# Local attention: the mask is added by VectorE, the maximum is subtracted by GpSimd, and TensorE has no mask products

### What does this kernel compute?

```python
def local_attention(q, k, v):            # WINDOW = 32, QK_SCALE = 8
    ...
    bk2, bv2 = (look(bk), look(bv))      # each window of 32 queries sees its own keys and the 32 before
    mask = (it < jb) | (it > jb + w) | (jb == -1)
    sim = jnp.einsum('bhwie,bhwje->bhwij', bq, bk2) * QK_SCALE
    sim = jnp.where(mask, -jnp.finfo(sim.dtype).max, sim)
    attn = jax.nn.softmax(sim, -1)
    out = jnp.einsum('bhwij,bhwje->bhwie', attn, bv2)
    return out.reshape(b, h, n, d)

def attn_layer(x, Wqkv, qs, ksc, Wo):
    ...
    q = l2norm(q) * qs
    k = l2norm(k) * ksc
    ...                                  # rotary tables on q and k
    out = local_attention(q, k, v)
    out = out.transpose(0, 2, 1, 3).reshape(b, n, INNER)
    return out @ Wo

for i in range(6):
    x = attn_layer(shift_tokens(x), Wqkv[i], q_scale[i], k_scale[i], Wo[i]) + x
    x = ffn_layer(shift_tokens(x), ln_g[i], ln_b[i], W1[i], b1[i], W2[i], b2[i]) + x
```

### Which lines change?

The masks stay in f32 and their copy to bf16 goes. TensorE's two mask products for each unit go, and each score product starts its own sum. VectorE adds the mask to the scores into a new buffer `masked` and takes the maximum of that; GpSimd, in a step of its own with lag 7, subtracts the maximum. The steps behind it come one turn later, the last lag is 11 instead of 10. On TensorE the order within a turn is different: the output product now stands right behind the query and key products, then come the transposes, the scores, the transposes of the probabilities, the products with V and the V projection.

```diff
-        LAST = 10
+        LAST = 11
...
                     if has(6):
-                        u, hp, a = place(b0, k, 6)
-                        pe.wait_ge(qkT_ready, u + 1)
+                        pe.wait_ge(qkT_ready, place(b0, k, 6)[0] + 1)
                         if reused(6, 1):
-                            pe.wait_ge(below_ready, u)
-                        for h in range(2):
-                            pe.matmul(bank[5 + h][:, 0:TPS * KEYS], core.ident_bf[:], masks[:].rearrange("p t k -> p (t k)"),
-                                      start=True, stop=False)
-                        both = qkT[:, a].rearrange("p n c -> p (n c)")
-                        for t in range(TPS):
-                            for jj in range(P // WINDOW):
-                                for h in range(2):
-                                    rows = slice(h * HD2, (h + 1) * HD2)
-                                    q0, k0 = t * P + jj * WINDOW, PAD + t * P + (jj - 1) * WINDOW
-                                    mm = pe.matmul(bank[5 + h][jj * WINDOW:(jj + 1) * WINDOW, t * KEYS:(t + 1) * KEYS],
-                                                   both[rows, q0:q0 + WINDOW], both[rows, k0:k0 + KEYS], start=False,
-                                                   stop=t == TPS - 1)
-                        mm.then_inc(scored, 1)
+                            pe.wait_ge(masked_ready, place(b0, k, 6)[0])
+                    if has(1):
+                        pe.wait_ge(v_ready, place(b0, k, 1)[0] + 1)
+                    if has(10):
+                        pe.wait_ge(probT_ready, place(b0, k, 10)[0] + 1)
+                        if (k - 10) % 4 == 0:
+                            pe.wait_ge(v_moved[(k - 10) % 16 // 8][(k - 10) % 8 // 4], moves_of(m, k, 10) + 16 * MOVES)
+                    if has(11):
+                        u, hp, a = place(b0, k, 11)
+                        pe.wait_ge(attT_ready, u + 1)
+                        if hp == 0 and reused(11, 8):
+                            pe.wait_ge(added, BS + sequence_of(b0, k, 11))
+                        if hp == 0:
+                            pe.matmul(bank[7][:, 0:LEN], core.ident_bf[:], zeros[:], start=True, stop=False)
+                        for t in range(TPS):
+                            mm = pe.matmul(bank[7][:, t * D:(t + 1) * D], attT[:, a, t, :], wo[:, t, hp, :],
+                                           start=False, stop=hp == PAIRS2 - 1 and t == TPS - 1)
+                        mm.then_inc(out_made, 1)
                     if has(5):
                         u, hp, a = place(b0, k, 5)
                         pe.wait_ge(unit_ready, u + 1)
...
                         mm.then_inc(flipped_qk, 1)
 
 
-                    if has(1):
-                        pe.wait_ge(v_ready, place(b0, k, 1)[0] + 1)
+                    if has(6):
+                        u, hp, a = place(b0, k, 6)
+                        both = qkT[:, a].rearrange("p n c -> p (n c)")
+                        for t in range(TPS):
+                            for jj in range(P // WINDOW):
+                                for h in range(2):
+                                    rows = slice(h * HD2, (h + 1) * HD2)
+                                    q0, k0 = t * P + jj * WINDOW, PAD + t * P + (jj - 1) * WINDOW
+                                    mm = pe.matmul(bank[5 + h][jj * WINDOW:(jj + 1) * WINDOW, t * KEYS:(t + 1) * KEYS],
+                                                   both[rows, q0:q0 + WINDOW], both[rows, k0:k0 + KEYS], start=True, stop=True)
+                        mm.then_inc(scored, 1)
                     if has(9):
-                        pe.wait_ge(probT_ready, place(b0, k, 9)[0] + 1)
-                        if (k - 9) % 4 == 0:
-                            pe.wait_ge(v_moved[(k - 9) % 16 // 8][(k - 9) % 8 // 4], moves_of(m, k, 9) + 16 * MOVES)
+                        u, hp, a = place(b0, k, 9)
+                        pe.wait_ge(prob_ready, u + 1)
+                        for t in range(TPS):
+                            mm = pe.transpose(PB[:, t * P:(t + 1) * P], prob_n[:, a, t].rearrange("p h c -> p (h c)"), core.ident[:])
+                        mm.then_inc(flipped, 1)
                     if has(10):
                         u, hp, a = place(b0, k, 10)
-                        pe.wait_ge(attT_ready, u + 1)
-                        if hp == 0 and reused(10, 8):
-                            pe.wait_ge(added, BS + sequence_of(b0, k, 10))
-                        if hp == 0:
-                            pe.matmul(bank[7][:, 0:LEN], core.ident_bf[:], zeros[:], start=True, stop=False)
-                        for t in range(TPS):
-                            mm = pe.matmul(bank[7][:, t * D:(t + 1) * D], attT[:, a, t, :], wo[:, t, hp, :],
-                                           start=False, stop=hp == PAIRS2 - 1 and t == TPS - 1)
-                        mm.then_inc(out_made, 1)
-
-
-                    if has(8):
-                        u, hp, a = place(b0, k, 8)
-                        pe.wait_ge(prob_ready, u + 1)
-                        for t in range(TPS):
-                            mm = pe.transpose(PB[:, t * P:(t + 1) * P], prob_n[:, a, t].rearrange("p h c -> p (h c)"), core.ident[:])
-                        mm.then_inc(flipped, 1)
-                    if has(9):
-                        u, hp, a = place(b0, k, 9)
-                        slot = (k - 9) % 16 // 8
+                        slot = (k - 10) % 16 // 8
...
                         dve.wait_ge(scored, u + 1)
-                        nc.vector.tensor_reduce(neg_top[:, a], raw, AX.X, ALU.max, negate=True).then_inc(topped, 1)
-                        dve.wait_ge(topped, u + 1)
                         if reused(6, 2):
-                            dve.wait_ge(expd, u - 1)
-                        nc.vector.tensor_tensor(below[:, a], raw, neg_top[:, a, :, :, None].to_broadcast([P, TPS, 2, KEYS]), ALU.add)\
-                            .then_inc(below_ready, 1)
-                    if has(10) and (k - 10) % 8 == PAIRS2 - 1:
-                        u, hp, a = place(b0, k, 10)
+                            dve.wait_ge(below_ready, u - 1)
+                        nc.vector.tensor_tensor(masked[:, a], raw, masks[:, :, None, :].to_broadcast([P, TPS, 2, KEYS]), ALU.add)\
+                            .then_inc(masked_ready, 1)
+                        dve.wait_ge(masked_ready, u + 1)
+                        nc.vector.tensor_reduce(neg_top[:, a], masked[:, a], AX.X, ALU.max, negate=True).then_inc(topped, 1)
...
+                    if has(7):
+                        u, hp, a = place(b0, k, 7)
+                        pool.wait_ge(topped, u + 1)
+                        if reused(7, 2):
+                            pool.wait_ge(expd, u - 1)
+                        nc.gpsimd.tensor_tensor(below[:, a].rearrange("p t h c -> p (t h) c"),
+                                                masked[:, a].rearrange("p t h c -> p (t h) c"),
+                                                neg_top[:, a].rearrange("p t h -> p (t h)")[:, :, None].to_broadcast([P, 4, KEYS]),
+                                                ALU.add).then_inc(below_ready, 1)
+                    if has(9):
+                        u, hp, a = place(b0, k, 9)
                         pool.wait_ge(inv_total_ready, u + 1)
-                        if reused(8, 2):
+                        if reused(9, 2):
                             pool.wait_ge(flipped, u - 1)
                         nc.gpsimd.tensor_tensor(prob_n[:, a].rearrange("p t h c -> p (t h) c"),
...
+                    if has(10):
+                        u, hp, a = place(b0, k, 10)
+                        if reused(10, 2):
+                            act.wait_ge(out_made, u - 1)
+                        nc.scalar.copy(attT[:, a], core.banks[:, 3:5, LEN:LEN + P]).then_inc(attT_ready, 1)
                     if has(9):
                         u, hp, a = place(b0, k, 9)
+                        act.wait_ge(flipped, u + 1)
                         if reused(9, 2):
-                            act.wait_ge(out_made, u - 1)
-                        nc.scalar.copy(attT[:, a], core.banks[:, 3:5, LEN:LEN + P]).then_inc(attT_ready, 1)
-                    if has(8):
-                        u, hp, a = place(b0, k, 8)
-                        act.wait_ge(flipped, u + 1)
-                        if reused(8, 2):
                             act.wait_ge(attended, u - 1)
                         nc.scalar.copy(probT[:, a].rearrange("p t q -> p (t q)"), PB[:, 0:LEN]).then_inc(probT_ready, 1)
                     if k % 8 == 5 and ahead and has(0):
```

More of the change, by code:

```diff
@@ L1266, in l2_feedforward @@
         tables = sb("r_tables", [P, 2, TPS, 2, HD2])
-        masks_f = sb("r_masks_f", [P, TPS, 2 * WINDOW])
-        masks = sb("r_masks", [P, TPS, 2 * WINDOW], BF16)
+        masks = sb("r_masks", [P, TPS, 2 * WINDOW])
         shifts = sb("g_shifts", [P, 4, P])
[L1270 to L1274, removed]
```

(53 more changed lines are left out.)

### What did one profiled run look like?

The page is one execution under the profiler, slowest core; times in us unless marked ns, Lnnn a source line. Parts: engine busy times, 40 slices in busy tenths (PEclk is TensorE's granted clock), DMA queues, the critical chain, the costliest instruction groups (busy, mean ns, idle before and its releaser), DMA issues. The chain is left out here.

```text
span 6694.4 us, 216974 instructions
## 1 busy us (share of the span) xinstructions
PE 6007.0 (90%) x81576; PEld 4862.0 (73%) x81576; DVE 4462.4 (67%) x11064; ACT 3301.9 (49%) x9681; POOL 2340.7 (35%) x2453
## 2 busy tenths in 40 slices
PE   5855599999699999989998999999899977998988
PEld 2243466666488778877887887788788866888988
DVE  6557544444588778868886887788688854333333
ACT  2623222222366556646664665566466633444444
POOL 0000100000277557736773775577377710000000
PEclk9975799999899999999999999999999987988989
DMA  0000000000122212212221222122122200000000
GB/s 14 1 8 3 7 1 0 0 0 0 44 66 65 63 47 64 66 42 66 67 65 44 66 65 63 47 64 65 42 67 66 65 22 15 14 0 14 0 14 13
DMA packets 258464, 240.14 MB, mean 36 GB/s; under 512 B 57680, under 2 KB 251744, under 8 KB 254960
## 3 DMA queue, kind: packets, MB, share of 16 engines
q1 hardware_dynamic: 257776, 229.85, 12.9%
HBM read 38.81 MB, written 2.10 MB: 6 GB/s over the span
## 5 line engine op out<-in xcount | busy, mean ns | idle before, releaser
L1642 POOL TENSOR_TENSOR w_rope<-w_by_cos,w_by_sin 128x512 f32<-128x512 f32 x768 | 976.4, 1271 | 70.3 <-DVE w_by_sin L1574 70.3
L1636 POOL TENSOR_TENSOR w_unit<-w_rope,w_inv_norm 128x512 f32<-128x512 f32 x768 | 800.8, 1043 | 277.6 <-issue 228.7
L1470 PE MATMUL banks<-w_w,w_xT 128*128 128x256 f32 x3072 | 799.3, 383 | 14.1 <-DVE w_by_sin L1574 14.1
L1688 ACT COPY w_v<-banks 128x256 f32<-128x256 f32 x768 | 285.8, 372 | 973.0 <-PE banks L1549 973.0
L1573 DVE TENSOR_TENSOR w_by_cos<-banks,w_cos 128x512 f32<-128x512 f32 x768 | 531.0, 691 | 273.3 <-ACT w_square L1659 267.3
L1626 POOL TENSOR_TENSOR w_prob_n<-w_prob,w_inv_total 128x256 f32<-128x256 f32 x768 | 480.3, 625 | 532.5 <-DVE w_inv_total L1609 524.8
L2164 ACT ACTIVATE m_hid<-banks,m_bias 128x256 f32<-128x256 f32 x1024 | 429.1, 470 | 383.2 <-PE banks L2131 376.7
L1470 PEld LDWEIGHTS banks<-w_w,w_xT 128*128 128x128 f32 x3072 | 528.1, 192 | 60.2 <-DVE w_by_sin L1574 19.6
L1249 ACT ACTIVATE a_prob<-banks,a_neg_top 128x256 f32<-128x256 f32 x512 | 237.8, 469 | 652.5 <-DVE a_neg_top L1107 652.5
L1549 PE MATMUL banks<-w_w,w_xT 128*128 128x128 f32 x3072 | 549.8, 302 | 7.8 <-ACT w_xT L1650 5.0
L2194 DVE SCALAR_TENSOR_TENSOR x<-banks,m_comb,x 128x128 f32 (+1 forms) x512 | 156.0, 346 | 586.1 <-PE banks L2141 586.1
(11 more groups left out here) (436 smaller groups left out, 12272.5 us busy)
## 6 DMA issues: line engine op xcount, KB each, us to landing
w_v_win<-w_v SPq DMA_DIRECT2D x2688, 64.0 KB, 2.0
w_v_win<-w_v SPq DMA_DIRECT2D x384, 32.0 KB, 1.9
w_w<-in_r_w SPq DMA_DIRECT2D x7, 1536.0 KB, 6.4
m_w<-in_m_w SPq DMA_DIRECT2D x8, 1024.0 KB, 5.8
w_wo<-in_r_wo SPq DMA_DIRECT2D x7, 1024.0 KB, 8.1
g_w<-in_g_w SPq DMA_DIRECT2D x6, 384.0 KB, 3.1
out_x<-x SPq DMA_DIRECT2D x1, 2048.0 KB, 8.7
g_w<-in_g_w SPq DMA_DIRECT2D x6, 192.0 KB, 2.9
```

The costliest lines, as they stand in the source:

```text
L1470: mm = pe.matmul(bank[a][:, t * 2 * P:(t + 1) * 2 * P], xT[:, slot, t * P:(t + 1) * P], w[:, hp, 0:2 * P], start=True, stop=True)
L1636: nc.gpsimd.tensor_tensor(unit[:, a].rearrange("p (g f) -> p g f", f=HD2), rope[:, a].rearrange("p (g f) -> p g f", f=HD2), inv_norm[:, a, ...
L1642: nc.gpsimd.tensor_tensor(rope[:, a], by_cos[:, a], by_sin[:, a], ALU.add).then_inc(roped, 1)
```

### How long did it take before?

| | |
|---|---|
| time, median of 3 runs | 6694.26 us (6692.56 to 6694.56) |
| time of the profiled execution | 6696.02 us |
| its span | 6694.4 us |
| TensorE products busy | 6007.0 us, 90% of the span |
| VectorE busy | 4462.4 us, 67% |
| ScalarE busy | 3301.9 us, 49% |
| GpSimd busy | 2340.7 us, 35% |
| granted TensorE clock | 0.938 of full speed |

### Faster or slower?

Change in run time: +3.6%.

| | before | after |
|---|---|---|
| time, median | 6693.41 us (4 runs, 6690.69 to 6694.56) | 6931.91 us (4 runs, 6926.38 to 6935.25) |
| span of the profiled execution | 6694.4 us | 6933.4 us |
| local attention, from the first V copy of layer 1 to the last of layer 6 | 3560.1 us | 3784.3 us |

The changed kernel is slower by 238.5 us: ratio 1.0356, with a 95% interval of 1.0338 to 1.0374.

The account below looks back on a forecast made before the run. TensorE was taken to bound local attention; 0.1 us lost in 7/8 of 768 turns gave 67 us, layer ends 12 more, less a few for overlap: 6765 us, 8 times in 10 between 6650 and 6830.

Parts of the forecast that it names:

- the wait opens: TensorE, before the output product: free at 3409.77, probT's copy ends 3410.02; idle 0.25 us and a signal, 0.3 to 0.35.
- the loop can't drift out of it: Local attention's loop: the V product ends each turn and the copies can't start before it, so the wait stays.
- a turn loses 0.20 us, gains about 0.30 and so nets 0.1: TensorE's turn: 0.20 us off for the masks, about 0.30 added by the wait, near +0.1 us, in seven turns of eight.
- The eighth turn: TensorE, one turn in eight: the next sequence's transposes stand ahead of the wait, so it was left out of the loss.
- a pipeline end costs 2 us a layer: End of each of six layers: one more turn of lag, some 2 us each, 12 us more in all.
- TensorE sets the pace: Local attention's steady state: TensorE busy 39.84 of 40 us, VectorE 35.72, GpSimd 29.25; one pair in 3.87 us.
- one more small pass fits on GpSimd: GpSimd in local attention: a pass of 625 ns adds 6.5 us in 40, 89% in all, which still fits.

### Why the direction was right and the size was not

The forecast was 6765 us, 71 us more than before; 238 us more were measured.

**The main cause is TensorE's new order.** In each turn (one new pair of heads of one sequence) it puts the output product, with a wait for ScalarE's last copy of the turn (probT), right behind the query and key products, and so leaves only those products to cover the three copies. With the old order put back and all else of the change kept, but for one small product more, the kernel took 6718.6 us instead of 6931.9, so the order costs 213 us of the 238. With the wait alone put off to behind the scores it took 6778.6, so 153 us are that one wait. The other 60 stayed with the order: the output product still waited for the copy before, its step behind the query and key products 0.99 us instead of 0.87, and the groups kept their new neighbours. The same order in the kernel before, masks and all, cost 291 us. The other 25 us hold two prices that nearly cancel. With one product of 8 columns in place of the masks the kernel before took 34 us less, and moving the mask to VectorE and the subtraction to GpSimd, with a turn more of lag, took 59 back. In the traces of local attention itself they are 37 us less and 43 back, a net of 6; of the 18 us between these two profiled executions, the kernel before and the one with the old order put back, 12 lie ahead of the sublayer, where the code is the same.

**That the wait opens, and that the loop can't drift out of it: right.** 0.30 to 0.35 us of idle time were forecast: 0.25 read from the row of probT's copy, and an allowance for the signal. The step (from one group's start to the next group's) from the query and key products to the output product grew from 0.87 to 1.22 us in the median turn, 0.35. The chain is closed: V product, three copies, all other products, next V product.

**That a turn loses 0.20 us, gains about 0.30 and so nets 0.1: wrong, and this is the step that failed.** The mean turn grew by 0.25 us, the commonest one by 0.32, from 3.85 to 4.17. The restart behind the wait and the new neighbours of the groups cost 0.17 of that, and the forecast put them at nothing. Four things stand behind the difference.

- The sum took 0.30 for the wait, the low end of its own range, less 0.20. With 0.35 it would have been 0.15.
- The masks were priced at the 0.20 us between their start and the scores'. When one product of 8 columns stands in their place, its step is still 0.10, and the commonest turn is 0.10 shorter than before, not 0.20. And behind the output product the transposes take 0.44 when mask products follow and 0.53 when the scores do. So going from full-size products to those of 64 rows seems to cost some 0.09 us by itself, which the step of the masks had held. The Trainium skill, "TensorEngine Tiling (Array Packing)", section Key Properties, says that changing the tiling mode drains TensorE; the longer step at the change, 0.53 for 0.44, fits that.
- Behind a wait TensorE also restarts more slowly. The output product's step is 0.52 us where the wait stands right before it. It is 0.44 in the one turn of eight in which the product that starts a new output sum stands between, and 0.45 before. The transposes of the probabilities take 0.37 behind the scores, and as a rule 0.31 behind the output product; but with the old order put back they took 0.37 there too in the turns in which TensorE had sat idle for them.
- The eighth turn, the one with the transposes of the next sequence, was put at nothing, though by the forecast's own terms it would have saved the 0.20 us of the masks. It grew by 0.09 us instead, from 4.27 to 4.36.

In medians: 0.35 for the wait, minus 0.20 for the masks, plus 0.04, 0.07 and 0.06 for the transposes of queries and keys, the output product and the transposes of the probabilities, which have another neighbour, is 0.32.

**That a pipeline end costs 2 us a layer, for one more turn of lag: too small, it was 6.4.** From the last V copy of a layer to the first of the next, 123.3 us became 129.8 on the mean. With the old order put back it was 126.0, so the longer lag and the moved passes cost 2.7, near the forecast, and the order the other 3.7, which the forecast left out. As the pipeline empties, TensorE has less to do while the copies go on, and the output product waits longer in both kernels: behind the last V copy of layer 1, five waits right before that product sum to 3.0 us before and nine to 6.6 us after. The timeline after, at the end of layer 1, where the V projection has already stopped:

```profile
2338.21 0.38 ACT L1698 COPY w_probT<-banks 128x256 f32<-128x256 f32 x1
...
2338.84 0.68 PE L1485 MATMUL banks<-w_wo,w_attT 128*128 128x128 f32 x4 [0.97 <-ACT w_probT L1698]
```

and before, at the same place:

```profile
2299.32 0.84 PE L1521 MATMUL banks<-w_wo,w_attT 128*128 128x128 f32 x4 [0.77 <-ACT w_probT L1700]
```

The granted clock is lower there too, 0.80 on the mean of the last 36 us of the layer's attention after and 0.88 of the last 30 before, so a part of the 6.4 us may be the clock's; how much was not separated.

**That TensorE sets the pace: only just.** It was busy for 39.84 of 40 us, but VectorE for 35.72. With the small product in place of the masks the commonest turn is 0.10 us less (3.75 for 3.85), while the mean turn fell by only 0.05. The turns around a new sequence stayed at 4.27 and 3.97 us. In others TensorE's weight loads waited for GpSimd's normalized probabilities, 18 times in 350 us.

**That one more small pass fits on GpSimd (its fourth for each unit; the forecast called it the third): true for its sum, not for its place.** With the old order back GpSimd is busy for 307 of 350 us, 88%, and TensorE's steps are short. Yet one turn in eight is 4.31 us there and 3.75 with the masks left out and nothing moved. The timeline of the kernel with the old order put back shows it (VectorE's add to x is L1582):

```profile
1952.81 0.41 DVE L1582 TENSOR_TENSOR x<-x,banks 128x256 f32 x1
...
1953.14 0.68 DVE L1588 TENSOR_REDUCE w_norm<-w_square 128x8 f32<-128x512 f32 x1
...
1953.78 0.61 POOL L1616 TENSOR_TENSOR w_below<-w_masked,w_neg_top 128x256 f32<-128x256 f32 x1
1953.85 0.57 DVE L1591 TENSOR_SCALAR w_norm<-w_norm 128x8 f32<-128x8 f32 x1
...
1954.34 0.40 DVE L1595 TENSOR_REDUCE w_total<-w_prob 128x4 f32<-128x256 f32 x1
...
1954.78 0.18 DVE L1599 RECIPROCAL w_inv_total<-w_total 128x4 f32<-128x4 f32 x1
...
1955.04 0.61 POOL L1625 TENSOR_TENSOR w_prob_n<-w_prob,w_inv_total 128x256 f32<-128x256 f32 x1 [0.64 <-DVE w_inv_total L1599]
...
1955.70 0.44 PE L1520 MATMUL banks<-ident,w_prob_n 128*128 128x128 f32 x2 [0.23 <-POOL w_prob_n L1625]
```

VectorE's clamp of 128x8 values (L1591, which keeps the norms above a lowest value) starts at 1953.85 and takes 0.57 us; the shortest take 0.17. It ends at 1954.42, as GpSimd's new pass, L1616, ends at 1954.39. The reciprocal, GpSimd's next pass and TensorE's transposes of the probabilities (idle for 0.23 us) come late in a row. In this turn the add to x has pushed the clamp behind GpSimd's rope pass; before, it found GpSimd idle there. Over the six layers 90 such clamps end with the new pass, at a mean of 0.57 us; with the masks left out 96 ran in 0.17. So this is read from the traces, and no run took it alone. Of the 43 us in local attention, the mean turns, which differ by 0.04 us, make some 30 in all. The longer ends of the layers, 126.0 us against 123.5 from V copy to V copy on the mean of five, make the other 13. That the late clamp is the whole of the 30 is not shown.

### What carries over to other kernels?

An engine that looks full hides what its work covers: before moving or removing a group, ask which other engine's work ran under it, and place each wait where the data is first needed, not with a neighbour's. In a loop in which one engine's last product feeds a second engine's copies, what stands between that product and the wait for the copies matters more than the sum of the products; here the order moved the time by 213 us and the masks by 34. A group's removal is worth what the distance between its neighbours shrinks by, not its own start-to-start.

### What did the runs show of the hardware that was not expected?

- **A tiny VectorE operation ends with GpSimd's pass.** The clamp of 128x8 values, SBUF to SBUF in f32, takes 0.17 us where GpSimd is idle. In the kernel before, 672 of 768 took 0.33 on the mean and ended 0.03 us after the end of a GpSimd pass, and the longest took 1.12. This fits the Trainium skill, "SBUF — State Buffer", section "SBUF: two separate sides": VectorE in a two-port mode and GpSimd share one pair of ports under an exclusive lock, and whichever starts second waits for the whole instruction of the other. That the clamp runs in such a mode no run shows. With the pass moved to GpSimd and the old order kept, the mean clamp went from 0.31 to 0.35 us, and 90 of them ran at 0.57, although GpSimd had time left.
- **Changing the shape of TensorE's products costs about 0.09 us, as far as these steps show.** Behind the output product, the step of the transposes of queries and keys was 0.53 us with 64-row products to follow and 0.44 with full-size ones, and a product of 8 columns ahead of the scores had a step of 0.10. The full-size products that followed were in bf16, and the 64-row ones in f32; but in the kernel before the output product, of four equal f32 products too, has a step of 0.45 with f32 transposes to follow, so the type does not explain it.
